# Two-layer transformer with routed experts: spreading the query and key halves by four transfers of all partitions

**Trace summary.** One profiled execution on the slowest core, in us unless ns is written; L12 is line 12 of the kernel. 1 busy time (PEld: TensorE's weight loads), 2 busy tenths in 40 slices (PEclk: granted clock), 3 DMA queues, 4 the chain that ended last, 5 costly groups with the idle time before them and its releaser, 6 DMA issues.

```text
span 1973.3 us, 51122 instructions
## 1 busy us (share of the span) xinstructions
PE 1495.7 (76%) x14774; PEld 1131.0 (57%) x14775; DVE 1270.4 (64%) x3715; ACT 972.8 (49%) x2051; POOL 1116.6 (57%) x1517
## 2 busy tenths in 40 slices
PE   2778877777887757999367787877878777599990
PEld 1455555555555436888345555555555555599990
DVE  2568777777787854555245777777777774555553
ACT  1355555555565534666224555555555554354540
POOL 2236656565565664777424566666666665466660
PEclk9988888888888958999657877777777786699995
DMA  6323334343343213333233444445444441333319
GB/s 157 46 40 56 55 52 56 50 55 52 52 57 48 48 42 102 98 95 106 59 49 53 68 60 70 64 64 71 62 67 65 62 61 39 90 92 85 87 58 255
DMA packets 141756, 140.53 MB, mean 71 GB/s; under 512 B 21006, under 2 KB 122268, under 8 KB 141664
## 3 DMA queue, kind: packets, MB, share of 16 engines
q1 hardware_dynamic: 123104, 104.45, 31.5%
q0 software_dynamic: 17408, 33.87, 6.4%
q10 hardware_dynamic: 1152, 1.07, 0.2%
HBM read 46.58 MB, written 42.37 MB: 45 GB/s over the span
## 4 chain that ended last, share of the span: by engine, by line
PE 27%; SPq 23%; DMA 22%; issue 12%; DVE 6%; POOL 6%; ACT 3%; DVEq 0%; POOLq 0%; ACTq 0%
SPq L364 21%; DMA stack<-halves 20%; PE ps L1012 6%; PE ps L793 4%; PE ps L1028 4%; POOL back_dram L602 3%; PE ps L810 3%; PE ps L818 3%; PE ps L948 2%; DVE halves L1241 2%; PE ps L1020 2%; DVE neg_max L1184 2%; POOL rows_dram L548 1%; DMA probs<-back_dram 1%; PE ps L1035 1%
## 5 line engine op out<-in xcount | busy, mean ns | idle before, releaser
L1184 DVE TENSOR_REDUCE neg_max<-ps 128x2 f32<-128x512 f32 (+1 forms) x768 | 500.6, 684 | 310.3 <-PE ps L810 306.8
L644 ACT ACTIVATE probs<-ps 128x1024 f32<-128x1024 f32 x384 | 392.1, 1021 | 363.9 <-PE ps L802 361.1
L560 POOL TENSOR_SCALAR_AFFINE_SELECT probs<-probs 128x512 f32<-128x512 f32 (+1 forms) x384 | 302.4, 788 | 336.9 <-ACT probs L644 334.0
L793 PE MATMUL ps<-stack 24*128 24x128 f32 (+1 forms) x2048 | 262.2, 362 | 289.2 <-DMA stack<-halves 125.6
L793 PEld LDWEIGHTS ps<-stack 24*128 24x128 f32 x2048 | 185.4, 234 | 426.1 <-issue 198.7
L602 POOL DMA_INDIRECT back_dram<-probs x288 | 282.8, 982 | 159.9 <-issue 119.1
L548 POOL DMA_INDIRECT rows_dram<-x_row,row_at x256 | 261.7, 1022 | 52.0 <-issue 50.8
L818 PE MATMUL ps<-probs,v_pad 128*32 128x256 f32 (+1 forms) x4096 | 274.1, 408 | 3.3 <-POOL probs L560 2.9
L802 PE MATMUL ps<-stack 26*128 26x256 f32 (+1 forms) x2048 | 254.4, 352 | 4.6 <-ACT probs L644 3.7
L810 PE MATMUL ps<-mask_b,ident_b 128*128 128x256 bf16 (+1 forms) x768 | 213.6, 366 | 0.0
L1012 PE MATMUL ps<-up_parts,xt_hi 128*128 x864 | 192.2, 298 | 2.3 <-issue 2.1
(11 more groups left out here) (162 smaller groups left out, 2918.7 us busy)
## 6 DMA issues: line engine op xcount, KB each, us to landing
stack<-halves SPq DMA_DIRECT2D x768, 64.0 KB
probs<-rows_dram SPq DMA_DIRECT2D x144, 130.0 KB, 2.1
y_back<-back_dram SPq DMA_DIRECT2D x64, 128.0 KB
probs<-back_dram SPq DMA_DIRECT2D x16, 512.0 KB, 7.0
back_dram<-probs POOLq DMA_INDIRECT x288
stack<-m_rows SPq DMA_DIRECT2D x256, 8.0 KB
rows_dram<-x_row,row_at POOLq DMA_INDIRECT x256
out<-X SPq DMA_DIRECT2D x8, 512.0 KB, 6.0
```

The lines of the kernel that those rows point to most:

```text
L560: nc.gpsimd.affine_select(out=view, in_=view, compare_op=ALU.is_ge, fill=0.0, base=0, pattern=[[0, heads], [1, P]], channel_multiplier=-1) ...
L644: nc.scalar.activation(dst, ps[:, BT[0]:BT[0] + 2, :].rearrange("p c (g q) -> p c g q", q=SEQ if kind < 2 else P), ACT.Exp, scale=SCALE)\
L793: nc.tensor.matmul(ps[:, BS[(2 * p + k) % 3], i * n:(i + 1) * n], stack[rows, b.ring, g, 0, qt * P:(qt + 1) * P], stack[rows, b.ring, g, 1 ...
L1184: nc.vector.tensor_reduce(neg_max[:, b.ring, 0, min(kind, 1), first:first + n], ps[:, BS[u % 3], :].rearrange("p (c k) -> p c k", c=n), AX ...
```

**Timings so far.**

- median of 3 runs: 1969.43 us
- profiled execution, its own time: 1975.07 us
- its span: 1973.3 us
- PE, DVE, POOL, ACT busy: 1495.7, 1270.4, 1116.6, 972.8 us
- mean granted TensorE clock, share of full speed: 0.827
- `stack<-halves`: 768 transfers of 64.0 KB
- `stack<-m_rows`: 256 transfers of 8.0 KB
- chain that ended last, by engine: PE 27%, SPq 23%, DMA 22%, issue 12%, DVE 6%, POOL 6%, ACT 3%

**Computes.**

```python
x = x + _L0_attn_ref(_layernorm(x), L0_attn_attn_W, L0_attn_attn_b, L0_attn_out_W, L0_attn_out_b)
x = x + _L0_ffn_ref(_layernorm(x), L0_ffn_gate, L0_ffn_W1, L0_ffn_b1, L0_ffn_W2, L0_ffn_b2)
x = x + _L1_attn_ref(_layernorm(x), L1_attn_qkv_w, L1_attn_qkv_b, L1_attn_out_w, L1_attn_out_b)
x = x + _L1_ffn_ref(_layernorm(x), L1_ffn_gate_kernel, L1_ffn_w0_kernel, L1_ffn_w1_kernel, L1_ffn_wo_kernel)
# attention, the second layer's: causal softmax
logits = jnp.einsum('bqhd,bkhd->bhqk', q, k)
logits = jnp.where(causal_mask, -jnp.inf, logits) * scale
att = jax.nn.softmax(logits, axis=-1)
out = jnp.einsum('bhqk,bkhd->bqhd', att, v).reshape(b, s, d) @ out_w + out_b
```

**Modification.** Within a slot of 32 partitions a head's feature r and part now stand at row 4 r + part, the maxima at part 3, so that one transfer from all 128 partitions of `halves` fills every fourth partition of `stack`. A batch takes three such transfers of 256 KB, one of 128 KB of zeros into the rows of part 3, and later one of 128 KB from all of `m_rows` into the same rows. The transfer of part 0 and the zeros are issued before the wait for the low halves. The matmuls contract over 32 rows where they had 24 (scores) and 26 (turned scores). VectorE's layer norm statistics and its choice of experts, GpSimd's reciprocal root and ScalarE's normalized rows each move behind another operation.

```diff
-        stacks_in = [[sem(f"stacks_in{r}_{half}") for half in range(2)] for r in range(RING)]
+        stacks_in = [sem(f"stacks_in{r}") for r in range(RING)]
...
-            def send_stack(b, c, part):
-
-                dst = stack[rows_of_slot(c, HD * part, HD), b.ring, :, :, :]
-                src = halves[32 * c:32 * c + 32, b.ring, (slice(0, 3, 2), slice(1, 3), slice(0, 4, 3))[part], :]
-                sp.dma_start(dst.bitcast(F32), src.bitcast(F32)).then_inc(stacks_in[b.ring][c // 2], 16)
-
-            def send_maxima(b, c):
-
-                sp.dma_start(stack[rows_of_slot(c, HD * PARTS, 2), b.ring, :, 0, :].bitcast(F32), m_rows[32 * c:32 * c + 2 * GROUPS, :].bitcast(F32)).then_inc(S["m_in"], 16)
+            def send_stack(b, part):
+
+                src = halves[:, b.ring, (slice(0, 3, 2), slice(1, 3), slice(0, 4, 3))[part], :]
+                sp.dma_start(stack[part:P:4, b.ring, :, :, :].bitcast(F32), src.bitcast(F32)).then_inc(stacks_in[b.ring], 16)
+
+            def maxima_rows(b):
+
+                return stack[PARTS:P:4, b.ring, :, 0, :].bitcast(F32)
...
                         after(sp, S["m_rep"], b, 1, 1, base)
                         sp.sem_inc(sp_passed)
-                        for c in range(SLOTS):
-                            send_maxima(b, c)
+                        sp.dma_start(maxima_rows(b), m_rows[:, :].bitcast(F32)).then_inc(S["m_in"], 16)
...
-                        for half in range(2):
-                            after(sp, S["st_ps"], at_ring, PAIRS, PAIRS - 1 + half, base)
-                            sp.sem_inc(sp_passed)
-                            if half == 0:
-                                after(sp, S["qk_lo_ok"], b, 1, 1, base)
-                                sp.sem_inc(sp_passed)
-                            for part in range(PARTS):
-                                for c in (2 * half, 2 * half + 1):
-                                    send_stack(b, c, part)
+                        after(sp, S["st_ps"], at_ring, PAIRS, PAIRS, base)
+                        sp.sem_inc(sp_passed)
+                        send_stack(b, 0)
+                        sp.dma_start(maxima_rows(b), no_rows[:, :]).then_inc(stacks_in[b.ring], 16)
+                        after(sp, S["qk_lo_ok"], b, 1, 1, base)
+                        sp.sem_inc(sp_passed)
+                        for part in range(1, PARTS):
+                            send_stack(b, part)
...
@@ GpSimd, attention
-                    if slot == 0 and (b0.exists or b5.exists):
-                        rstd_of(b0, b5)
                     if slot % 2 == 1 and b3.exists:
                         select_pair(b3, slot // 2)
+                    if slot == 1 and (b0.exists or b5.exists):
+                        rstd_of(b0, b5)
...
@@ ScalarE, attention (xn)
-                    if slot == 1 and b0.exists:
+                    if slot == 2 and b0.exists:
...
@@ TensorE, score and turned
-                    rows = rows_of_slot(c, 0, HD * PARTS)
+                    rows = quarter(c)
...
-                    rows = rows_of_slot(c, 0, HD * PARTS + 2)
+                    rows = quarter(c)
...
-                            if p < 2:
-                                stacks_done(pe, b, layer, p)
+                            if p == 0:
+                                stacks_done(pe, b, layer)
...
@@ VectorE, attention: the block of stats_of (slot 0) goes behind the tensor_reduce of the scores
-                    if slot == 2 and b6.exists:
+                    if slot == 3 and b6.exists:
```

More of the change, by code:

```diff
@@ L129, in build @@
         m_rows = sb("m_rows", [P, SEQ], F32R)
+        no_rows = sb("no_rows", [P, SEQ])
         halves = sb("halves", [P, RING, 4, SEQ], F32R)
@@ L278, in after, with stacks_done, quarter @@
                 eng.wait_ge(s, b.number * per + (base * per + per))
-        HALF_DMAS = PARTS * (SLOTS // 2)
-        def stacks_done(eng, b, layer, half):
+        STACK_DMAS = PARTS + 1
+        def stacks_done(eng, b, layer):
             if b.exists:
-                eng.wait_ge(stacks_in[b.ring][half], (b.turn + (layer * TURNS[b.ring] + 1)) * (16 * HALF_DMAS))
-        def rows_of_slot(c, first, count):
-            return slice(32 * c + first, 32 * c + first + count)
+                eng.wait_ge(stacks_in[b.ring], (b.turn + (layer * TURNS[b.ring] + 1)) * (16 * STACK_DMAS))
+        def quarter(c):
+            return slice(32 * c, 32 * c + 32)
         def after_norms(eng, s, first, second, layer):
@@ L498, in _ @@
             ins.then_inc(lanes_ok, 1)
+            nc.gpsimd.memset(no_rows[:, :], 0.0)
             for r in range(RING):
+                nc.gpsimd.memset(stack[:, r, :, 0, :].bitcast(F32), 0.0)
                 ins = nc.gpsimd.memset(stack[:, r, :, 1, :].bitcast(F32), 1.0)
@@ L682, in attention @@
                         after(act, S["mt_ps"], b2, 1, 1, base)
-                        after(act, S["m_in"], b3, 16 * SLOTS, 16 * SLOTS, base)
+                        after(act, S["m_in"], b3, 16, 16, base)
                         nc.scalar.activation(m_rows[:, :], ps[:, BA, 0:SEQ], ACT.Copy).then_inc(S["m_rep"], 1)
@@ L697, in attention @@
                         after(act, S["qk_ps"], b0, 1, 1, base)
-                        for half in range(2):
-                            stacks_done(act, at(RING), layer, half)
+                        stacks_done(act, at(RING), layer)
                         for t in range(2):
@@ L837, in attention @@
                             if q == 0:
-                                after(pe, S["m_in"], b3, 16 * SLOTS, 16 * SLOTS, base)
+                                after(pe, S["m_in"], b3, 16, 16, base)
                                 after(pe, S["p_exp"], b4, PAIRS, PAIRS, base)
@@ L1149, in attention @@
                     kind, c = u // 4, u % 4
[L1151 to L1158, removed]
                     if slot == 6 and b2.exists:
@@ L1185, in attention @@
                                                 AX.X, ALU.max, negate=True).then_inc(S["s_max"], 1)
+                    if slot == 0 and (b0.exists or b5.exists):
+                        if layer == 0 and b0.exists and b0.least == 0:
+                            dve.wait_ge(x_first, 16)
+                        if layer and b0.exists and b0.least == 0:
+                            nc.vector.memset(neg_max[:, :, 1, :, :], 3e38).then_inc(no_floor, 1)
+                        if layer == 0 and b0.exists and b0.least == FIRST:
+                            dve.wait_ge(x_rest, 16)
+                        stats_of(b0, b5)
                     if slot == 1 and b3.exists and layer == 0:
```

**After the run.** Run time went down by 11.9%.

The kernel takes 1737.1 us (median of 4 runs, 1731.03 to 1743.35) where the kernel before took 1972.73 us beside it: a ratio of 0.8807, 95% interval 0.8764 to 0.885, or 235.6 us less. The profiled execution spans 1736.9 us.

A forecast was written before the change was run, and what follows sets the result against it. The prediction took the batch-to-batch attention loop, held up by its transfers, as the bound: 2.3 us a turn over 64 turns, some 150 us, gives about 1820 us. The range was 0.9 to 3.8 us a turn.

The forecast's parts named there:

- The attention passes run a loop through the projection, the halves, the transfers and the scores: Attention passes: one turn takes 21.04 us, with 8.29 us issuing twelve transfers and 7.69 us waiting for the last to land.
- Fewer issues take over 6 us off the leg: Stack transfers: two issues after the low halves instead of twelve, at 0.74 us each, save over 6 us of issuing.
- The transfer shrinks less: Stack transfers: 10.5 us of engine time for 768 KB become 12.5 us for 896 KB; the leg falls 3 to 4 us.
- The way to a slower kernel: Stack transfers: engines stay at 0.67 busy from SBUF-to-SBUF traffic, 896 KB take 18.6 us, kernel about 2090 us; chance slower 0.09.
- A turn can hardly go below 16.5 us at this clock: Attention loop: TensorE busy 156.64 and VectorE 147.46 of 200 us limit the gain, counted as 2.3 us a turn.
- The first layer gains less: First attention pass: TensorE's own wait for the transfers is only 28.5 us, so it gains less.
- The orders are the smaller gain: First attention pass: ScalarE waited 46.6 us of 400 for GpSimd's shift; the exponential TensorE needs now goes first.

**Why the prediction was right, and what it mis-sized.**

The main cause of the 235.6 us: the transfers that spread the split queries and keys into the stack no longer hold up the turn from batch to batch. TensorE's waits for them (matmuls and weight loads added up) fell from 207.0 to 10.3 us. With the new transfers alone and all orders old, the kernel took 1800.29 us against 1966.77 beside it. The remaining 63 us come from the new orders, which need the new transfers: by themselves they made the kernel 17 us slower (0.9%).

Point by point; the leg is the time from the first issue of a batch's transfers to their landing:

- *The attention passes run a loop through the projection, the halves, the transfers and the scores, and the transfers are 16 of its 21 us.* Right. Issues and landings of these transfers were some 60% of the chain in either pass before and, past the start of a pass, none of it after. In two runs with sixteen small transfers a batch, alike but for the rows that they write, the leg was 17.3 and 13.1 us; 64 times the difference is 272 us, and the kernels, 2311.0 and 2043.3 us, differ by 268.
- *Fewer issues take over 6 us off the leg.* Right: the twelve issues that took about 9 us became four in 2.65 us. The number matters by itself: cutting the transfers in four, with the rows still spread, took the kernel from 1737 to 2043 us, and the issues of a batch then lasted 11.0 us.
- *The transfer shrinks less: 10.5 us of engine time for 768 KB become 12.5 us for 896 KB, so that the leg falls by 3 to 4 us.* This is the step that failed, in size. It let engine time grow with bytes. In the one batch read, the engine time was 3.1 us, not 12.5; that of the whole queue fell from 622 us (31.5% of 1973.3) to 393 us (22.6% of 1736.9) with 14% more bytes. The bytes of a batch were through about 5 us after the first issue: the leg fell by some 11 us, 6 of them issuing and 5 the wait for the landing, and left the path altogether. The cause of the shorter engine time is the placement of the rows, not the size of the transfers. Small transfers to every fourth partition took 391 us of it, the same ones to eight neighbouring partitions 666 us. (The 10.5 us were a little high as well: they took the 0.67 of one stretch of 2 us for the whole leg, whose mean was 0.58.)
- *The way to a slower kernel: the engines stay as slow because of the traffic between partitions of SBUF, and not because of its small pieces.* It did not come, and neither of the two was the cause. The traffic between partitions ran at 278 GB/s in the kernel after, and small pieces to spread rows took no more engine time than large ones (391 and 393 us).
- *A turn can hardly go below 16.5 us at this clock, so that 2.3 us a turn are gained.* The turn came near 16.5 us by luck, since the reason does not hold. The mean turn (31 of them between the first and the last high halves of a pass) is 17.2 us in the first pass and 16.8 us in the second, for 20.6 and 20.7; 235.6 us are 3.7 us for each of the 64. But the 16.5 us stood for a TensorE that is never idle, and now it is busy 166.47 of 200 us in the second pass, 13.9 us of a turn; VectorE, with 167.11 us, is busy as long. TensorE's granted clock in 1200 to 1400 us rose from 0.76 to 0.89 meanwhile, where the prediction had taken it as fixed. What the clock is worth by itself was not measured.
- *The first layer gains less, because TensorE's own wait for the transfers there is only 28.5 us.* It did gain less, 103 us where the second gained 122, but that wait was a poor measure of it: issues and landings were as large a part of the chain in the first pass (62%) as in the second (60%).
- *The orders are the smaller gain: ScalarE no longer waits for GpSimd's shift ahead of an exponential that TensorE needs.* Smaller, right. But no term of the sum held them, and on top of the new transfers they are worth 63 us. In part they pay that way: with ScalarE's line put back alone, TensorE's wait for the exponential went from 62.1 to 359.8 us and the kernel to 1839.6 us. But ScalarE's line new on top of the transfers gave 22 of the 63 us; the other 41 came only with VectorE's and GpSimd's moves, which the prediction did not name.

The gain lay just inside the range, 3.7 us a turn where it ended at 3.8, since one leg fell off the path instead of growing shorter, and since the orders came on top. What bounds the turn now is spread over engines: the chain of the whole kernel, feed-forward passes included, has TensorE 47%, GpSimd 14%, VectorE 11%. Why the orders alone cost 17 us stays open; the trace shows only that TensorE's wait for the stack grew from 207.0 to 265.2 us. Not tried apart either: that part 0 and the zeros are issued before the wait for the low halves, and that TensorE waits once for the whole stack where it waited for two halves.

**What to carry to other kernels.**

Where a transfer between partitions holds up a loop, count apart what its issues cost and what its landing costs, and look at the rows that it writes: the same bytes and packets took 6.33 or 2.07 us to land after the last issue, by eight neighbouring rows or every fourth row. A layout whose rows are interleaved so that one transfer covers all partitions gains on both. Read an engine's busy time at the clock of its stretch: with a wait gone, the clock rose and the floor worked out from it no longer held. Reorder the other engines after the longest wait is gone, and move the consumer along with its producer: on top of the new transfers, the statistics moved without their reader made the kernel 39 us slower (1839.6 us for 1800.3), and with it 63 us faster.

**What the runs showed of the hardware.**

The time of a transfer into SBUF followed the rows written. With the same sixteen small transfers a batch (64 and 32 KB, 896 KB in all, 11.0 us of issuing), 17.3 us passed from the first issue to the landing where each wrote eight neighbouring partitions, 53 GB/s, and 13.1 us where each wrote every fourth partition of 32, 70 GB/s; the engine time of the queue differed by 1.7 times. In transfers of 256 KB to every fourth partition of all 128, the rate was 278 GB/s over 3.3 us (all queues together). An issue costs SyncE about the same whether it moves 64 KB (about 0.7 us) or 256 KB (0.60 us).

The longer contraction shows no cost: the quickest score matmul took 267 ns over 24 rows before the change and 267 ns over 32 rows after it.

With the transfers to eight neighbouring partitions the granted clock fell where TensorE had stood still. TensorE is idle while it waits for the landing, and the stretch behind that wait runs at 0.50, the lower of the two levels (1.2 GHz):

```profile
418.00:420.00 2.00, 0.00 (x0) 0.00 (x0) 0.00 (x0) 0.00 (x0) 0.00 (x0) 0.50 0.66 88
...
424.00:426.00 2.00, 2.00 (x12) 1.15 (x10) 1.29 (x2) 1.24 (x3) 0.86 (x2) 0.50 0.00 0
```

From the kernel before to the one after, with the wait for the stack gone, TensorE's busy time fell by 117.6 us with every matmul still there, and its mean granted clock rose from 0.827 to 0.900. How much of the gain the clock makes was not tried apart.
